# Converting w_down to bf16 inside the down projection instead of during the attention stage

## What was changed

The bf16 copy in DRAM is gone. `wdp_prep` and its two buffers are removed, with all waits on its stores. In the down projection each chunk's weights are loaded as f32 from `wd` itself, in two halves of 2 MB (rows of 128 f32 elements), through three staging buffers, and VectorE casts each half into the bf16 buffer. As both sweeps read all of w_down, it is read as f32 twice.

```diff
     for g in range(NG):
-        if g > 0:
-            wdp_prep(g - 1)
...
-    wdp_prep(NG - 1)
...
-    wdp_last = [wdp_spill[126], wdp_spill[127]]
+    wdp_last = []
...
+    wd_st2 = [A.alloc(NIC * 64) for _ in range(3)]
     wd_b = [A.alloc(NIC * 64, BF16) for _ in range(2)]
...
-                t_wc = kb.dma("sync", wd_b[par][:],
-                              d_wdb[:, fc * 4 * 2048:(fc + 1) * 4 * 2048],
-                              ["dWD0", "dWD1"][fc % 2],
-                              [wd_read.get(fc - 2)] +
-                              (ph4a_tail if sweep == 0 and fc == 0 else []))
-                casts = [t_wc]
+                casts = []
+                for hf in range(2):
+                    srcw = wd[hf * (I // 2):(hf + 1) * (I // 2),
+                              fc * 128:(fc + 1) * 128].rearrange("(c p) d -> p c d", p=128)
+                    hfs = (2 * fc + hf) % 3
+                    t_wl = kb.dma("sync",
+                                  wd_st2[hfs][:].rearrange("p (c d) -> p c d", d=128),
+                                  srcw, ["dWD0", "dWD1", "dWDB0"][hfs],
+                                  [wdst_free.get(hfs)] +
+                                  (ph4a_tail if sweep == 0 and fc == 0 else []))
+                    t_c = E("vector", lambda e, par=par, hf=hf, hfs=hfs: e.tensor_copy(
+                        wd_b[par][:].rearrange("p (c d) -> p c d", d=128)
+                        [:, hf * (NIC // 2):(hf + 1) * (NIC // 2), :],
+                        wd_st2[hfs][:].rearrange("p (c d) -> p c d", d=128)),
+                        [t_wl, wd_read.get(fc - 2),
+                         ph4a_tail[2] if sweep == 0 and fc < 2 else None], "DVE")
+                    wdst_free[hfs] = t_c
+                    casts.append(t_c)
+                t_wc = casts[-1]
```

More of the change, by code:

```diff
@@ L299, in build_nc @@
     y_sb = A.alloc(256, BF16)
-    wdp_st2 = [A.alloc(8 * 128)]
-    wdp_bf2 = [A.alloc(8 * 64, BF16)]
     wqv = wq_bf[:].rearrange("p (c d) -> p c d", d=256)
@@ L786, in build_nc @@
     wd_read = {}
+    wdst_free = {}
     out_toks = []
```

## What the kernel has to compute

```python
xn = _layernorm(x)
s = attention(xn, w_atten, w_proj)            # x, s: (4, 2048, 2048)
h = silu(xn @ w_gate) * (xn @ w_up)           # (4, 2048, 8192)
h_sparse = _sparsify_2to4(h)                  # the 2 largest of each 4 by |h|
g = silu(h_sparse @ w_down)                   # w_down: (8192, 2048) f32
x = x + s * g
```

## Baseline

| | us |
|---|---|
| time before, median of 2 runs (4376.77 to 4590.95) | 4483.86 |
| the profiled execution's own time | 4401.13 |
| span of its slowest core (core 7) | 4399.6 |
| TensorE matmuls busy | 2789.8 (63%) |
| VectorE busy | 1340.0 (30%) |
| ScalarE busy | 604.0 (14%) |
| `d_wdb` store and reload: 128 loads of 512 KB, 128 stores of 256 KB, 32 reloads of 2048 KB | |

### One profiled run, no edit

The page is one execution under the profiler, slowest core; times in us unless marked ns, Lnnn a source line. Parts: engine busy times, 40 slices in busy tenths (PEclk is TensorE's granted clock), DMA queues, the critical chain, the costliest instruction groups (busy, mean ns, idle before and its releaser), DMA issues.

```text
span 4399.6 us, 35311 instructions; the slowest of 8 cores (4299.7 to 4399.6 us)
## 1 busy us (share of the span) xinstructions
PE 2789.8 (63%) x12592; PEld 1201.0 (27%) x12592; DVE 1340.0 (30%) x2151; ACT 604.0 (14%) x1102; POOL 387.0 (9%) x548
## 2 busy tenths in 40 slices
PE   2383580852826709438175065888889888859698
PEld 0140230411303104013041022333344444324344
DVE  4521311312213112121131010465666766610001
ACT  1121030120201202102012000111111111100000
POOL 0001101001010020110100110000100100101011
PEclk7696795876958859669587588989999999979899
DMA  4302303214023041140311443655565565265664
GB/s 145 122 14 66 110 4 106 68 36 140 3 79 96 11 111 57 51 124 4 92 44 31 140 176 84 165 120 136 129 159 136 134 162 135 57 206 208 208 210 167
DMA packets 400844, 467.02 MB, mean 106 GB/s; under 512 B 12192, under 2 KB 339872, under 8 KB 396192
## 3 DMA queue, kind: packets, MB, share of 16 engines
q1 hardware_dynamic: 354080, 309.54, 24.8%
q0 software_dynamic: 46592, 155.22, 11.6%
HBM read 393.41 MB, written 71.30 MB: 106 GB/s over the span
## 4 chain that ended last, share of the span: by engine, by line
PE 47%; DMA 25%; DVE 13%; issue 7%; SPq 2%; ACT 2%; POOL 2%; DVEq 0%; ACTq 0%; POOLq 0%
DMA arena<-wd 15%; PE ps L814 10%; PE ps L727 9%; PE ps L371 7%; PE ps L425 5%; PE ps L472 4%; DMA d_hT<-arena 3%; PE ps L489 3%; PE ps L495 3%; PE ps L460 3%; DVE arena L507 2%; SPq L66 2%; DMA arena<-wgu 2%; DVE arena L332 2%; DMA d_s<-arena 2%
## 5 line engine op out<-in xcount | busy, mean ns | idle before, releaser
L727 PE MATMUL ps<-arena 128*128 128x512 bf16 x4096 | 947.5, 390 | 31.7 <-DVE arena L703 31.7
L371 PE MATMUL ps<-arena 128*128 128x512 bf16 x1536 | 364.4, 392 | 848.8 <-DVE arena L351 848.8
L727 PEld LDWEIGHTS ps<-arena 128*128 128x128 bf16 x4096 | 408.8, 101 | 515.8 <-issue 72.1
L814 PE MATMUL ps<-arena 128*128 128x512 bf16 x2048 | 453.7, 384 | 76.7 <-issue 40.6
L371 PEld LDWEIGHTS ps<-arena 128*128 128x128 bf16 x1536 | 152.4, 100 | 1053.4 <-issue 883.6
L507 DVE RECIPROCAL arena<-ps 1x512 f32<-1x512 f32 x32 | 107.1, 3345 | 757.1 <-PE ps L489 757.1
L332 DVE CAST arena<-arena 128x1024 bf16<-128x1024 f32 x128 | 88.9, 695 | 810.2 <-DMA arena<-wd 810.2
L814 PEld LDWEIGHTS ps<-arena 128*128 128x128 bf16 x2048 | 206.6, 101 | 323.6 <-issue 81.8
L476 ACT ACTIVATE arena<-ps 128x512 bf16<-128x512 f32 x384 | 229.3, 597 | 316.5 <-PE ps L472 312.2
L569 PE MATMUL ps<-arena 128*128 128x512 bf16 x512 | 127.7, 406 | 198.3 <-DVE arena L557 151.4
L425 PE MATMUL ps<-arena 128*128 128x256 bf16 x2048 | 231.1, 274 | 0.0
(11 more groups left out here) (72 smaller groups left out, 1898.5 us busy)
## 6 DMA issues: line engine op xcount, KB each, us to landing
arena<-wgu SPq DMA_DIRECT2D x128, 1024.0 KB, 12.3
arena<-wd POOLq DMA_DIRECT2D x128, 512.0 KB, 4.9
arena<-d_wdb SPq DMA_DIRECT2D x32, 2048.0 KB, 10.6
d_wdb<-arena POOLq DMA_DIRECT2D x128, 256.0 KB, 2.3
arena<-xT SPq DMA_DIRECT2D x4, 4096.0 KB, 15.6
arena<-wkT SPq DMA_DIRECT2D x8, 2048.0 KB, 13.6
arena<-wvT SPq DMA_DIRECT2D x8, 2048.0 KB, 9.5
arena<-wqT SPq DMA_DIRECT2D x8, 2048.0 KB, 10.0
```

The source lines that it names most:

```text
L371: tok = E("tensor", lambda e, f=f, h2=h2, bank=bank, tile=tile, wv_=wv_: e.matmul(ps[bank][:], wv_[:, f, h2 * 128:(h2 + 1) * 128], xnv[:, ...
L727: tok = E("tensor", lambda e, f=f, tc=tc, bank=bank, gv=gv: e.matmul(ps[bank][:], xnv[:, f, tc * 128:(tc + 1) * 128], gv[:, f, :], start=( ...
L814: tok = E("tensor", lambda e, ic=ic, bank=bank, wdv=wdv: e.matmul(ps[bank][:], wdv[:, ic, :], hTv[:, ic, :], start=(ic == 0), stop=(ic == ...
```

## Measured

Change in run time: -12.9%.

| | before | changed |
|---|---|---|
| median of all executions, us | 4556.99 (10 runs, 4376.77 to 4728.12) | 3935.97 (11 runs, 3801.24 to 4137.73) |
| ratio of undisturbed executions | | 0.8709, 95% interval 0.8632 to 0.8786 |
| profiled execution, us | 4401.13 | 3835.47 |
| its span, slowest core (core 7 in both), us | 4399.6 | 3833.9 |

The kernel became 13% faster.

What follows compares the result with a forecast made beforehand. It took VectorE's in-order casts to hold up TensorE before, and transfers to bind the down projection after: 4400 - 890 + 218 + 20 = 3748 us, less some 40 us, about 3710 us, between 3600 and 3860 us.

Steps and rivals of the forecast that it cites:

- The gain: Attention stage and wait ahead of the projection: removing 128 pieces of 6.9 us each from VectorE's path takes 880 to 900 us off.
- one weight cast of about 2.3 us at a boundary: Between head pairs of the attention stage: this cast and the load of the wq tile stay, as before.
- The price in the down projection: Down projection: 32 chunks go from 14.2 to 21 us, 218 us back, plus 20 us for the sweep starts.
- the overlap: Down projection: transfers bind at 18 to 23 us per chunk, say 21 us, while casts of 4.6 us per chunk hide.
- the transfer price: Down projection: f32 loads in 512 B rows, 16 to 21 us per chunk, other 0.5 MB about 2 us; 218 us over 32 chunks.
- The rate: 512 B rows, read from wgu loads: back to back 1 MB landed every 4.1 us, at worst every 5.2 us.
- The sweep starts: Down projection: the f32 start of each sweep behind the hT loads may add 20 us together.
- The credit for a steadier clock: Attention stage: some 40 us off because TensorE no longer starts each pair from a long idle time.
- The rival told in the prediction: Down projection: three staging buffers leave the queue unfilled, 49 us per chunk, 1120 us back, 4630 us; chance of slower 0.02.

## Looking back

### Why the prediction was right in direction and wrong in the price of the down projection

The forecast was 3710 us, between 3600 and 3860 us. The profiled execution took 3835.5 us, the median of all executions 3936 us.

**The main cause of the measured outcome.** The kernel became faster because VectorE, which works its list in order, no longer stands behind 128 round trips of loading w_down pieces while the weights of the next pair of heads lie ready. TensorE's wait for the K weights fell from 848.8 to 63.3 us and the wait ahead of the projection from 151.4 to 35.8 us; in all 892.4 us left these two stretches. With the transfers of these pieces put back and only the casts left out the kernel took 3955.3 us, the K wait stayed at 63.6 us and the attention stage ended 28 us later than in the changed kernel: there order made the loss, not traffic. Ahead of the projection the transfers do count, since its loads wait for the last pieces: 103 of the 115.5 us came back with them. The Trainium skill says as much of these queues: in "PSUM — Partial Sum Buffer", section "Engine vs sequencer instructions", "ScalarE/VectorE/GpSimdE queues are strict FIFO". The trace agrees, with 16 casts of 0.69 us holding a ready cast back by some 110 us at each boundary between pairs. Against this gain stands a loss of 340.2 us in the down projection. The two parts add nearly: with the round trips kept and only the down projection changed the kernel took 4784.2 us, and TensorE waited 843.9 us for the K weights again.

**The gain was priced rightly.** The prediction multiplied 128 pieces by their step of 6.9 us, read from two successive casts, and took 880 to 900 us off. The trace has 776.9 + 115.5 = 892.4 us. It also left one weight cast of about 2.3 us at a boundary; the wait that stayed was 4.1 us.

**The price in the down projection was too low: 238 us forecast, 340.2 us measured.** The step that failed is the overlap: the prediction let the stage turn from TensorE to transfers at about 21 us per chunk (128 output rows, 64 matmuls) while the casts, 4.6 us per chunk, hide, and it gave no reason why they should. They did not hide, and the chunk took 23.9 us. In the changed kernel the casts of chunk n+1 stand in VectorE's list behind the product and the addition of chunk n, which wait for chunk n's last matmul. So silu, product, addition and two casts, 7.2 us, come between any two chunks, with TensorE idle. With half of the weight bytes loaded the kernel took 3817.6 us, the transfer engines fell from 78% to 42% busy and the chunk stayed at 23.9 us: transfers do not set it. With the casts of chunk n+1 moved ahead of the epilogue (silu, product, addition) of chunk n the stage fell by 55 us, and with both edits by 328 us, to 548.2 us. It is the same fault that the change removed from the attention stage, put in at another place, and the code alone shows it: the diff puts the loads and casts of a chunk directly ahead of its matmuls, and there the epilogue of the chunk before already stands in VectorE's list.

**The idle gaps also cost clock, which the prediction had left out here.** The 64 matmuls of a chunk took 16.7 us instead of 14.2. After each gap of 7.2 us the first dozen are 0.43 us apart instead of 0.22, which is the 1.2 GHz level of the two; inside the matmul part of a chunk the granted clock was 0.85, in a gap 0.65. Over the stage this is 76 us. With the gaps gone, when the casts were moved and the bytes halved together, the same matmuls ran at 1.00 and 14.2 us. The Trainium skill's page "TensorE: Matmul & The Clock Gate", section "HAM oscillation — how this bites in real kernels", tells of a loop of matmuls and waits, there for transfers, that starts cold on every round; this trace agrees, 2.5 us per chunk.

**The size of the transfer price was also on the low side.** With the casts moved ahead of the epilogue, so that transfers do bind, the stage took 821.8 us, 286 us over that of the kernel before, where the prediction had 238. So of the 102 us that were missed about 55 belong to the order of the list and the rest does not. Chunks came every 21.8 and 23.0 us in the two sweeps, against a forecast of 21 us within 18 to 23. The rate had been read from eight successive casts at the start of another stage: 4.1 us per MB over four of their intervals, and 5.2 us "at worst", which is the mean of all seven; single intervals were as long as 8.9 us. The sweep starts, priced at 20 us together, cost 46.8 us more in the changed kernel and 36 us more with the casts moved.

**The credit for a steadier clock was mistaken.** The prediction took 40 us off because TensorE would start each pair from a shorter idle time. The granted clock of the attention stage did rise from 0.76 to 0.90, but its matmul time stayed (1185.11 and 1185.75 us busy): the low clock before stood over idle time. The attention stage before and after, by window (time, busy time and number of instructions of each engine, granted clock, share of the transfer engines, GB/s):

```profile
core 7: us, PE busy (x) PEld busy (x) DVE busy (x) ACT busy (x) POOL busy (x), PEclk, DMA share, GB/s
199.00:2396.00 2197.00, 1185.11 (x5280) 491.54 (x5280) 457.14 (x488) 352.19 (x640) 189.08 (x257) 0.76 0.22 64
199.00:1617.00 1418.00, 1185.75 (x5280) 492.17 (x5280) 379.26 (x376) 352.13 (x640) 25.59 (x31) 0.90 0.12 37
```

The 13.5 us gained later, in the projection and the gate and up stage, are within what these stages varied by among kernels that share their code (1285 to 1364 us).

**The sum.** 102 us more were given back than forecast and 26.5 us of the 40 us credit did not come; less 2.4 us at the gain, that is the 126 us from 3708, the unrounded sum, to 3834, the span of the profiled execution. The rival told in the prediction, staging that pays a whole landing time for each MB and ends at 4630 us, did not occur: the chunk took 23.9 us, not 49.

### What to carry to other kernels

On an engine that works in order, ask of each instruction moved there what stands ahead of it in that engine's list and what that one waits for; work for the next round belongs ahead of this round's epilogue. A short busy time (here 0.69 us per cast, 2% of the span in all) says nothing of such a loss; the step between successive instructions does. Where two limits lie close together, here 23.9 and 22 to 23 us per chunk, taking one away shows little (33 or 55 us), and only taking both away (328 us) shows what each hides: price the second limit before you judge an edit that lifted the first.

### What the runs showed of the hardware that was not expected

With rows of 512 B the transfer engines were nearly full at a far lower rate than with longer rows. With casts moved, the 40 slices of 3100 to 3300 us, in the down projection's first sweep, average 222 GB/s with the engines near full:

```profile
DMA  9999989899998989787988989899899979897988
...
DMA packets 76290, 44.47 MB, mean 222 GB/s; under 512 B 680, under 2 KB 74701, under 8 KB 76284
```

In the kernel before, where rows of hT (1 KB) and of the bf16 weights (16 KB) are loaded together at the start of the second sweep, the same engines moved 334 GB/s:

```profile
4125.00:4161.00 36.00, 0.04 (x1) 0.07 (x2) 1.39 (x2) 0.60 (x1) 1.60 (x3) 0.57 1.02 334
```

The Trainium skill's page "DMA: Bandwidth & Descriptors", section "Specifications", gives 512 B as the least transfer for line rate; these runs differ, and the measurement decides: at 512 B they had about two thirds of the rate of the longer rows. No run varied the row length alone, and it need not be the whole cause: with half of the weight bytes loaded, in rows of the same length, the engines moved 116 GB/s at 42% busy, which by proportion is an estimated 276 GB/s at full use, against 250 GB/s with all bytes (225 at 90%). The share of the other transfers, in longer rows, is larger there.

The cost of a gap was nearly constant. On the slowest cores 24 of the 30 gaps between chunks were 7.22 us long in the changed kernel and 26 of 30 with half loads, the others 6.99 to 7.58 us, and the 64 matmuls behind a gap took 16.15 to 16.73 us, against 14.2 us without gaps.
